# A mixture of 32 small experts: dense over all rows, or sorted into blocks of the chosen six

**Profile.** The page is one execution under the profiler, slowest core; times in us unless marked ns, Lnnn a source line. Parts: engine busy times, 40 slices in busy tenths (PEclk is TensorE's granted clock), DMA queues, the critical chain, the costliest instruction groups (busy, mean ns, idle before and its releaser), DMA issues. The chain is left out here.

```text
span 2321.8 us, 41474 instructions
## 1 busy us (share of the span) xinstructions
PE 1930.1 (83%) x12550; PEld 1510.1 (65%) x12550; DVE 1621.7 (70%) x3424; ACT 1098.2 (47%) x2462; POOL 818.7 (35%) x842
## 2 busy tenths in 40 slices
PE   5799862999999576998588879999979849999970
PEld 2455452999999443343466657777759849999970
DVE  5567367888888766884677657777755358888855
ACT  1166511444444223876200057777765337777740
POOL 2134321555555330000155657777750410000005
PEclk9789775999999787999798989999999969999995
DMA  3423002222220043220233532223237245555523
GB/s 126 137 72 86 24 1 95 70 88 90 68 95 9 0 142 98 72 71 20 82 91 108 147 107 93 106 90 113 90 111 251 88 185 212 226 208 197 216 86 97
DMA packets 116150, 247.98 MB, mean 107 GB/s; under 512 B 15000, under 2 KB 55576, under 8 KB 110944
## 3 DMA queue, kind: packets, MB, share of 16 engines
q1 hardware_dynamic: 109536, 233.79, 29.9%
q0 software_dynamic: 3072, 8.39, 1.1%
q10 hardware_dynamic: 3456, 4.72, 0.8%
HBM read 157.73 MB, written 87.82 MB: 106 GB/s over the span
## 5 line engine op out<-in xcount | busy, mean ns | idle before, releaser
L559 POOL TENSOR_SCALAR d_att_probs<-d_att_probs,d_att_rinv 128x128 f32<-128x128 f32 (+3 forms) x256 | 276.6, 1086 | 115.3 <-DVE d_att_rinv L570 114.7
L1447 DVE SCALAR_TENSOR_TENSOR b_acc<-bank,b_gates,b_acc 128x256 f32<-128x256 f32 x512 | 212.4, 477 | 41.4 <-PE bank L1360 41.4
L1415 POOL TENSOR_TENSOR b_moe_act_low<-b_moe_act,b_moe_act_high 128x512 fp32r<-128x512 f32 x136 | 176.5, 1298 | 177.0 <-ACT b_moe_act_high L1390 177.0
L457 PE MATMUL wide<-d_att_k,d_att_q 128*128 128x128 f32 (+3 forms) x512 | 182.2, 438 | 16.0 <-DMA d_att_k<-k_dram 16.0
L2110 PE MATMUL wide<-e_moe_hT_high,e_moe_w_high 128*128 128x256 f32 x644 | 183.0, 284 | 11.4 <-DVE e_moe_w_low L2180 11.4
L510 ACT ACTIVATE d_att_probs<-wide,d_att_nmax 128x128 f32<-128x128 f32 (+3 forms) x256 | 136.6, 533 | 111.6 <-DVE d_att_nmax L565 111.6
L2110 PE MATMUL wide<-e_moe_hT_low,e_moe_w_high 128*128 128x256 f32 x644 | 182.8, 284 | 0.0
L2110 PE MATMUL wide<-e_moe_hT_high,e_moe_w_low 128*128 128x256 f32 x644 | 182.8, 284 | 0.0
L2243 POOL DMA_INDIRECT e_out_got<-y_slots,e_pos x32 | 32.1, 1002 | 392.3 <-PEq L2237 383.1
L912 DVE TENSOR_REDUCE c_att_rmax<-wide 128x2 f32<-128x1024 f32 x128 | 152.6, 1220 | 22.4 <-PE wide L689 21.8
L2180 DVE TENSOR_TENSOR e_moe_w_low<-e_moe_w,e_moe_w_high 128x768 fp32r<-128x768 f32 x161 | 151.6, 956 | 19.3 <-ACT e_moe_w_high L2140 16.9
(11 more groups left out here) (359 smaller groups left out, 6026.7 us busy)
## 6 DMA issues: line engine op xcount, KB each, us to landing
e_moe_w<-in_e_w SPq DMA_DIRECT2D x23, 2688.0 KB, 9.6
h_slots<-b_moe_zero SPq DMA_DIRECT2D x16, 1280.0 KB, 6.9
q_dram<-d_in_rot SPq DMA_DIRECT2D x64, 256.0 KB, 3.3
d_att_q<-q_dram SPq DMA_DIRECT2D x16, 1024.0 KB, 5.0
o_dram<-d_att_o SPq DMA_DIRECT2D x64, 256.0 KB, 2.0
d_out_oT<-o_dram SPq DMA_DIRECT2D x32, 512.0 KB, 5.3
b_moe_w<-in_b_w SPq DMA_DIRECT2D x17, 512.0 KB, 4.0
e_moe_h<-h_slots SPq DMA_DIRECT2D x23, 256.0 KB, 2.7
```

The source lines that it names most:

```text
L457: nc.tensor.matmul(stile[qt], qs[s][:, u, qt * P:(qt + 1) * P], ks[s][:, 0, 0:w], start=True, stop=False)
L559: g.tensor_scalar(tile, tile, rinv[:, j, qt:qt + 1], None, ALU.mult).then_inc(scaled, 1)
L1415: g.tensor_tensor(ap[1][:, u % 4, :], act[:, u % 4, :], ap[0][:, u % 4, :], ALU.subtract).then_inc(act_low, 1)
L1447: nc.vector.scalar_tensor_tensor(out=tile, in0=y, scalar=gate, in1=tile, op0=ALU.mult, op1=ALU.add).then_inc(acc_done, 1)
```

**Timings so far.**

| what | us |
|---|---|
| time, median of 3 runs (lowest to highest) | 2319.77 (2313.30 to 2321.77) |
| profiled execution, its time / its span | 2321.77 / 2321.8 |
| first mixture, first statistics at 327.06 to those of the next stage at 812.18 | 485.1 |
| of it, before the first expert matmul at 397.70 | 70.6 |
| of it, the experts, to 783 | 385.3 |
| TensorE busy over the span | 1930.1 (83%) |
| VectorE / ScalarE / GpSimd busy over the span | 1621.7 / 1098.2 / 818.7 |
| load of 2688 KB of expert weights in the second mixture, issue to landing (median) | 9.6 |
| fill of 1280 KB of the second mixture's table | 6.9 |

**Computes.**

```python
def _L0_ffn_ref(hidden_tensor, Wr, br, W1, W2, Ws1, Ws2):
    D, M, E, K, G, KG, SH, SCALE = 256, 128, 32, 6, 8, 4, 256, 2.5
    def _route(xf, Wr, br):
        s = jax.nn.sigmoid(xf @ Wr.T + br)
        sg = s.reshape(T, G, E // G)
        group_w = jax.lax.top_k(sg, 2)[0].sum(-1)
        top_g = jax.lax.top_k(group_w, KG)[1]
        ...
        idx = jax.lax.top_k(masked, K)[1]
        w = jnp.take_along_axis(s, idx, axis=1)
        w = w / (w.sum(-1, keepdims=True) + 1e-20)
        return (idx, w * SCALE)
    idx, w = _route(xf, Wr, br)
    gate = jnp.zeros((T, E), w.dtype).at[jnp.arange(T)[:, None], idx].add(w)
    def step(acc, ew):
        w1, w2, g = ew
        h = jnp.square(jax.nn.relu(xf @ w1.T)) @ w2.T
        return (acc + g[:, None] * h, None)
    acc, _ = jax.lax.scan(step, jnp.zeros_like(xf), (W1, W2, gate.T))
    shared = jnp.square(jax.nn.relu(hidden_tensor @ Ws1.T)) @ Ws2.T
    return shared + moe_out

x = x + _layernorm(_L0_ffn_ref(_layernorm(x, axis=-1), ...), axis=-1)
```

**Change tried.** The experts now run only on the rows that chose them. routed_dispatch does norm, router, gates and the shared expert group by group, ranks the rows of each expert with matmuls against a triangle of ones, and scatters six copies of each normed row, with its gate and its place behind it (264 numbers), into a DRAM table h_rows, where each expert has a range of its own; 256 rows of padding are written behind the last row of each. The weights of all 32 experts are loaded and split into high and low parts in SBUF, once. relu2_blocks goes through 79 blocks of 256 rows, a number that always suffices; a block that isn't needed works on padding. Per block the rows are loaded and transposed, ScalarE copies the weights of the block's expert into one of three buffers, and the scaled result is scattered to its place in y_rows, where each row has seven places (six experts and the shared one). Places beyond the table are dropped. gather_rows loads the seven, sums them on VectorE, and norms and adds the sum to x. The zero fill of the second mixture's table moves into relu2_blocks. router_input, sigmoid_gates, relu2_experts and add_normed_sum go away. New arrays are built on the host: b_ids (each row's places) and b_pad (256 rows of zeros whose place lies beyond the table).

Cut to the lines that move data or work (statistics, the gates' operations, semaphores and most buffers are left out):

```diff
+BLOCKS0 = (K0 * T - E0) // SLOTS + E0
+RANGE0 = T + SLOTS
+SPARE0 = E0 * RANGE0
+HW0 = D + 8
+Y0 = K0 + 1
+WC0 = KT * M0
...
+def routed_dispatch(c, name, a, iota, before, weights0, h_rows, y_rows, h_slots, block_expert, block_start):
...
+        def pad(eng, e):
+            at = eng.value_load(pad_row[0:1, e:e + 1], min_val=0, max_val=SPARE0 - SLOTS)
+            eng.dma_start(h_rows[bass.ds(at, SLOTS), :], a["b_pad"]).then_inc(padded, 16)
...
+                for g in range(WG):
+                    sp.dma_start(group_of(g)[1], a["b_w"][CHUNK * g:CHUNK * (g + 1)].rearrange("e p n -> p e n")).then_inc(w_in[g], 16)
...
+                def fill(b, q):
+                    t = NQ * b + q
+                    if q == 0:
+                        s_.wait_ge(marked, b + 1)
+                    if t >= 2:
+                        s_.wait_ge(landed[t % 2], 16 * K0 * (t // 2))
+                    nc.scalar.activation(rows[t % 2][:, :, 0:D], c.x[:, t:t + 1, :].to_broadcast([P, K0, D]), ACT.Identity,
+                                         bias=offset[:, t:t + 1], scale=root[:, t:t + 1]).then_inc(rows_ready, 1)
+                    nc.scalar.copy(rows[t % 2][:, :, D:D + 2], marks[:, t, :, :]).then_inc(rows_ready, 1)
...
+                def split_weights(g):
+                    s_.wait_ge(w_in[g], 16)
+                    high, low = group_of(g)
+                    nc.scalar.copy(high.bitcast(F32R), low).then_inc(w_high, 1)
...
+                s_.wait_ge(pads_ready, 1)
+                for e in range(E0 // 2, E0):
+                    pad(s_, e)
...
+                def scatter(b, q):
+                    t = NQ * b + q
+                    if q == 0:
+                        g.wait_ge(pos_ready, b + 1)
+                    g.wait_ge(rows_ready, 2 * t + 2)
+                    for k in range(K0):
+                        g.indirect_dma_start(h_rows[:, :], bass.IndirectOffsetOnAxis(ap=slot[:, t, k:k + 1], axis=0),
+                                             rows[t % 2][:, k, :], None).then_inc(landed[t % 2], 16)
...
+                def place(b):
+                    tiles = slice(NQ * b, NQ * b + NQ)
+                    v.wait_ge(ranked, b + 1)
+                    link(nv.tensor_tensor(base[:, :, :], rank.rearrange("p (q e) -> p q e", e=E0),
+                                          first_row[:, :].unsqueeze(1).to_broadcast([P, NQ, E0]), ALU.add))
+                    link(nv.tensor_tensor(prod[:, :, :, :], eq[:, :, :, :], base[:, :, :].unsqueeze(2).to_broadcast([P, NQ, K0, E0]), ALU.mult))
+                    link(nv.tensor_reduce(posf[:, :, :], prod[:, :, :, :], AX.X, ALU.add))
+                    nv.tensor_copy(slot[:, tiles, :], posf[:, :, :]).then_inc(pos_ready, 1)
...
+def relu2_blocks(c, name, weights0, h_rows, y_rows, h_slots, block_expert, block_start):
...
+    RING = 6
+    ROUNDS = BLOCKS0 // RING
...
+        wb = [sb(f"w{i}", [P, 2, WC0 + D], F32R) for i in range(3)]
+        hs = [sb(f"h{i}", [P, NI, HW0]) for i in range(RING)]
...
+                def load(m, i, again):
+                    at = sp.value_load(block_start[0:1, bass.ds(RING * m + i, 1)], min_val=0, max_val=SPARE0)
+                    if again:
+                        sp.wait_ge(y_first, RING * m + (i - RING + 1))
+                        sp.wait_ge(y_second, RING * m + (i - RING + 1))
+                    sp.dma_start(hs[i][:, :, :], h_rows[bass.ds(at, SLOTS), :].rearrange("(i p) d -> p i d", p=P)).then_inc(h_in[i], 16)
+                def fill(part):
+                    n = ROWS // FILLS
+                    sp.dma_start(h_slots[bass.ds(part * n, n), :].rearrange("(p i) d -> p i d", p=P), zero[:, :, :].to_broadcast([P, n // P, D])
+                                 ).then_inc(filled, 16)
+                for i in range(RING):
+                    load(0, i, False)
+                sp.wait_ge(zero_ready, 1)
+                for part in range(4):
+                    fill(part)
+                with sp.Fori(1, ROUNDS) as m:
+                    for i in range(RING):
+                        load(m, i, True)
+                    fill(m + 3)
...
+                    k_ = 0
+                    for k in range(KT):
+                        for x, y in PRODUCTS:
+                            mm = nc.tensor.matmul(ph[i % 2][:, 0:SLOTS], wb[i % 3][:, x, k * M0:(k + 1) * M0], hT[i % 2][y][:, k, :],
+                                                  start=(k_ == 0), stop=(k_ == 3 * KT - 1))
+                            k_ += 1
...
+                        pe.wait_ge(y_second, n - 1)
+                    for q in range(NI):
+                        for k_, (x, y) in enumerate(PRODUCTS):
+                            mm = nc.tensor.matmul(py[i % 2][q][:, 0:D], ap[i % 2][x][:, q * P:(q + 1) * P],
+                                                  wb[i % 3][:, y, WC0:], start=(k_ == 0), stop=(k_ == 2))
...
+                def round_of(m, fresh, final):
+                    for i in range(RING):
+                        up(*ahead(m, i, 1), fresh)
+                        if not (final and i > RING - 3):
+                            turn(*ahead(m, i, 3), fresh)
+                        down(m, i, fresh)
...
+                def keep_hT(m, i):
+                    a.wait_ge(tr_done, RING * m + i + 1)
+                    nc.scalar.copy(hT[i % 2][0][:, :, :], tr[i % 2][:, :].rearrange("p (k s) -> p k s", k=KT)).then_inc(hT_high, 1)
+                def choose(m, i, fresh):
+                    expert = a.value_load(block_expert[0:1, bass.ds(RING * m + i, 1)], min_val=0, max_val=E0 - 1)
+                    if not (fresh and i < 3):
+                        a.wait_ge(down_done, RING * m + (i - 2))
+                    nc.scalar.copy(wb[i % 3][:, :, :], weights0[:, bass.ds(expert, 1), :, :].rearrange("p a b n -> p (a b) n")).then_inc(w_ready, 1)
+                def rectify(m, i):
+                    a.wait_ge(up_done, RING * m + i + 1)
+                    nc.scalar.activation(relu[i % 2][:, :], ph[i % 2][:, 0:SLOTS], ACT.Relu).then_inc(relu_ready, 1)
+                def high_act(m, i):
+                    a.wait_ge(act_ready, RING * m + i + 1)
+                    nc.scalar.copy(ap[i % 2][0][:, :], act[i % 2][:, :]).then_inc(act_high, 1)
+                def keep_y(m, i, fresh):
+                    a.wait_ge(down_done, RING * m + i + 1)
+                    if not (fresh and i < 3):
+                        a.wait_ge(y_sent[i % 3], 64 * m + 32 * (i // 3))
+                    nc.scalar.activation(ys[i % 3][:, 0, :], py[i % 2][0][:, 0:D], ACT.Copy, scale=hs[i][:, 0, D:D + 1]).then_inc(y_first, 1)
+                def round_of(m, fresh, final):
+                    for i in range(RING):
+                        rectify(*ahead(m, i, 1))
+                        if not (final and i > RING - 3):
+                            keep_hT(*ahead(m, i, 3))
+                        high_act(*ahead(m, i, 1))
+                        keep_y(m, i, fresh)
+                        if not (final and i > RING - 3):
+                            choose(*ahead(m, i, 3), fresh)
...
+                def low_hT(m, i):
+                    v.wait_ge(hT_high, RING * m + i + 1)
+                    nv.tensor_tensor(hT[i % 2][1][:, :, :], tr[i % 2][:, :].rearrange("p (k s) -> p k s", k=KT), hT[i % 2][0][:, :, :],
+                                     ALU.subtract).then_inc(hT_low, 1)
+                def square(m, i):
+                    v.wait_ge(relu_ready, RING * m + i + 1)
+                    nv.scalar_tensor_tensor(out=act[i % 2][:, :], in0=ph[i % 2][:, 0:SLOTS], scalar=0.0, in1=relu[i % 2][:, :],
+                                            op0=ALU.max, op1=ALU.mult).then_inc(act_ready, 1)
+                def low_act(m, i):
+                    v.wait_ge(act_high, RING * m + i + 1)
+                    nv.tensor_tensor(ap[i % 2][1][:, :], act[i % 2][:, :], ap[i % 2][0][:, :], ALU.subtract).then_inc(act_low, 1)
+                def keep_y(m, i, fresh):
+                    v.wait_ge(down_done, RING * m + i + 1)
+                    if not (fresh and i < 3):
+                        v.wait_ge(y_sent[i % 3], 64 * m + 32 * (i // 3))
+                    nv.tensor_copy(dest[i % 3][:, :], hs[i][:, :, D + 1]).then_inc(dest_ready, 1)
+                    nv.tensor_scalar(ys[i % 3][:, 1, :], py[i % 2][1][:, 0:D], hs[i][:, 1, D:D + 1], None, ALU.mult).then_inc(y_second, 1)
+                def round_of(m, fresh, final):
+                    for i in range(RING):
+                        square(*ahead(m, i, 1))
+                        if not (final and i > RING - 3):
+                            low_hT(*ahead(m, i, 3))
+                        low_act(*ahead(m, i, 1))
+                        keep_y(m, i, fresh)
...
+                def send(m, i):
+                    n = RING * m + i
+                    g.wait_ge(y_first, n + 1)
+                    g.wait_ge(y_second, n + 1)
+                    g.wait_ge(dest_ready, n + 1)
+                    for q in range(NI):
```

(250 more changed lines are left out.)

512 lines of the change are left out of this document (301 added, 211 removed).

**After the run.** New time over old: 1.0322, so slower.

The changed kernel takes 2393.14 us (median of 4 runs, 2390.70 to 2396.96) against 2319.38 us. The estimated ratio is 1.0322, with a 95% interval of 1.0305 to 1.0339. It is slower, and outside the forecast range. The profiled execution has a span of 2393.2 us.

What follows compares the result with a forecast made beforehand. ScalarE was to bound the blocks and GpSimd's scatters to pace the dispatch: 165 + 245 + 70 + 4 = 484 us for the first mixture against 485.1, so 2322 us, no change, range 2275 to 2370.

Steps and rivals of the forecast that it cites:

- The forecast's own sum: First mixture: dispatch 165, blocks 245, gather 70 and barriers 4 us make 484 us, against 485.1 before.
- the 4 us that the forecast set aside for barriers: First mixture: barriers, 4 us of the 484 us sum.
- TensorE bounds the dense experts, and the blocks take that away: Experts: TensorE busy 385.2 of 385.3 us before; about 79 blocks at 2.0 us each leave ScalarE as the bound.
- A block of about 2.9 us on ScalarE, 245 us with fill and drain: Blocks: 2.35 us of passes and copy plus 0.6 us register read; 229 us in all, 16 to fill and drain.
- GpSimd did not bound the blocks, as said: Blocks: GpSimd's two scatters, 1.26 us apart, stay just below ScalarE's pace, at 2.5 us a block.
- A dispatch of 165 us, paced by 96 scatters in a row at 1.26 us: Dispatch: scatters on GpSimd take 121 us; 34 us of norm, router and gates ahead, landing and padding behind.
- the 10 us for landing and padding: End of the dispatch: landing and padding behind the last scatter, 10 us.
- A gather of 70 us, bound by its loads: Gather: reads 14.7 MB in some 50 us, plus a last reduction, norm and add; 70 us.
- The way to slower, a falling clock and 3.4 us a block: Blocks: TensorE waits in each, its clock falls from 0.99, a block takes 3.4 us, kernel 2362 us; slower overall 0.46.

**Why the prediction was wrong.**

**The outcome.** The forecast was no change, 2322 us with 2275 to 2370; the kernel takes 2393.1. (The forecast's own sum, 484 us against 485.1, would give 2318.7 us; the 2322 that it named lies 3 us above without a term for it.) Against that 484 us the mixture took 557.3: 62 us more in the dispatch, 9 in the blocks and 6 in the gather, where these parts include the 4 us that the forecast set aside for barriers. The main cause is the dispatch: it takes 227.0 us where norm, router and gates took 70.6. With the gather, 76.3 us where the norm behind took 24.9, this is 207.8 us of new work around the experts, against 135.6 us gained in them (389.6 to 254.0). The runs show that the dispatch carries the time. VectorE makes there two small tables, which give each block of 256 rows its expert and its first row. With these made last, behind all else, the kernel took 2380.4 us, 12.7 less; with the padding of the DRAM table issued early besides, 2373.8, 19.4 less; with the tables and the padding as they were and the shared expert's work left out of the dispatch, which the result needs, 2351.1, 42.0 less.

**TensorE bounds the dense experts, and the blocks take that away: right.** TensorE's busy time there fell from 385.2 to 185.7 us. That is 2.35 us a block, not the 2.0 that were estimated, but still less than ScalarE's 2.6.

**A block of about 2.9 us on ScalarE, 245 us with fill and drain: near in size, in part by luck.** A block took 2.95 us on the mean and the part 254.0 us. The forecast added 2.35 us of copies and passes and 0.6 us for the read of the expert's number from SBUF, which it had worked out from SyncE's issues. ScalarE was busy for 2.6 us a block (205.0 / 79), with the scaling of the result at 0.47 us, not 0.4, and at most 0.2 us of the read was exposed; the rest are other waits. So an error of each sign nearly cancelled. Fill and drain, 254.0 less 230.3 from the first block's copy of weights to the last, took 23.7 us, forecast 16. GpSimd did not bound the blocks, as said: ScalarE waited only 4.6 us in all for results to be sent.

**A dispatch of 165 us, paced by 96 scatters in a row at 1.26 us: this step failed.** It has three pieces. The start was right: 33.3 us to the first scatter, forecast 34. The scatters took 169.2 us from the first start (353.8) to the last end (523.0), forecast 121. The end took 24.6 us, forecast 10.

The 48 us in the middle are in GpSimd's rows: 13.6 us of waits for the places of the next group, 13.8 us for ScalarE's fills, two pauses of 4.1 and 5.4 us around the norm's roots, which GpSimd makes between scatters, and scatters longer than 0.96 us (105.8 us for 96, so 13.6 more, over half of it in five that started while VectorE was splitting the experts' weights into high and low parts); less 2.7 us for the nine usual gaps of 0.3 us among them, that makes 47.8. The forecast put the 96 scatters in a row with nothing between them, and did not follow a group of 512 rows through the fixed orders of the engines: places, shared expert, norm, transposes, router, gates, next places. That chain takes 40.8 us a group, and 24 scatters only 30.2. From the second group's places to the third's, for instance, the shared expert was done at 407.7 us, the logits came at 418.4, the gates were done at 432.0 and the places at 436.6, after 394.2 for the group before. With the shared expert left out the groups came every 34.8 us, and GpSimd waited for places only at the start. The granted clock of TensorE over the dispatch was 0.55; what the chain would take at full clock no run shows. And the tables of the blocks, 19 us on VectorE just ahead of the last shared expert, stopped ScalarE's last fills and the padding behind them; made last, they gave back 15.2 us of the dispatch.

The end was too small because the 10 us for landing and padding were not worked out from the padding's bytes. It is 8.7 MB from DRAM to DRAM, and with the last scatters it fills the DMA engines for 30 us (share 1.01 between 506 and 536 us), so that the last twelve landed a median 15.9 us after their issue, against 2.6 us for all 96. GpSimd's drain of 7.9 us came behind that. With the padding issued early the end took 12.2 us.

**A gather of 70 us, bound by its loads: mis-sized and wrongly bound.** It took 76.3 us. The forecast had 50 us of loads and 20 us of sums, norm and add. VectorE's sums over seven strided places took 3.17 us a tile, 49.7 us in all, and only the first sum waited for a load.

**The way to slower, a falling clock and 3.4 us a block: not what happened.** The granted clock was 0.92 over the blocks and 1.00 from 600 to 700 us, and a block took 2.95 us on the mean and 2.82 there, not 3.4. The time was lost ahead of the blocks, for which the forecast had named no way to be slower.

Even with the 165 us that were forecast the kernel would, by subtraction, not have gained: 2393.1 less 62 is 2331, half a per cent above 2319.4.

**What to carry to other kernels.**

Fewer products say nothing of the time until the sorting has been priced as a chain of its own: follow one group through every engine's fixed order, compare that with the largest busy sum, and take the longer. Look at what stands last on each in-order queue before a barrier; here two small tables that could have been made later and a padding that could have been issued earlier cost 22.6 us of the dispatch, by the profiles. Price a transfer by its bytes at the moment it runs, for others wait to land behind it.

**What the runs showed of the hardware.**

GpSimd's drain at the barrier behind the 96 scatters took 7.898 us in the changed kernel and in each of the three experiments, to the nanosecond, whether other engines were waiting or not. Behind the 158 scatters of the blocks it took 3.977 us, so it does not simply grow with their number, and behind the gather, in which GpSimd makes no scatter, 3.369 us; what sets it is open.

A scatter on GpSimd can be held by VectorE. In the changed kernel five scatters started while VectorE subtracted one 128x2048 tensor in SBUF from another (2.28 or 2.29 us, the split of the weights), and each ended 0.83 to 0.84 us after the subtraction; they took 1.94 to 2.85 us instead of 0.96. The first of them:

```profile
370.72 2.28 DVE L1370 TENSOR_TENSOR b_weights<-b_weights 128x2048 f32<-128x2048 f32 x1
```

```profile
370.99 2.85 POOL L1262 DMA_INDIRECT h_rows<-b_in_rows,b_in_slot  x1 [0.30 <-issue]
```

The scatters beside the blocks' tables took up to 1.68 us, at 481 to 491 us. With the tables made last, five of 1.67 to 1.68 us stood beside them again, at 504 to 514 us: they moved with VectorE's work.
